# Eight places for the experts' rows, half of them in buffers that the scatter is done with

## The edit

The ring of the experts' rows gets eight places: the four of XG, which stays as large as it was, and the four buffers of XR, whose last scatters ScalarE already waits for before the first row load. The first eight loads are issued together, and the load of turn j + 8 after turn j. The ring's semaphores become eight; the second attention goes on with the first four of them, at counts that follow from the ring's size. The eight semaphores of the last eight weight pairs become four, each shared by two neighbouring pairs, and a turn waits until both pairs of its semaphore have landed.

```diff
-RING = 4
+RING = 8
-AGAIN = 8
+AGAIN = 4
...
-        XG = sb("XG", [128, RING, XT])
+        XG = sb("XG", [128, 4, XT])
+        EXPERT_ROWS = [XG[:, r, :] for r in range(4)] + [XR[:, r, :] for r in range(4)]
...
-                    signal = ld_again[(j - NW) % AGAIN]
+                    signal = ld_again[(j - NW) // 2]
...
-                    last = nc.tensor.transpose(bank[u][:, c * 128:c * 128 + 128], XG[:, j % RING, c * 128:c * 128 + 128],
+                    last = nc.tensor.transpose(bank[u][:, c * 128:c * 128 + 128], EXPERT_ROWS[j % RING][:, c * 128:c * 128 + 128],
...
-                    pe.wait_ge(ld_again[(j - NW) % AGAIN], (j - NW) // AGAIN * 32 + 32)
+                    pe.wait_ge(ld_again[(j - NW) // 2], 64)
...
-                nc.vector.tensor_scalar(SI[:, j:j + 1], XG[:, v, XW:XT], CO[:, C_HALF:C_HALF + 1], None, ALU.add)
+                nc.vector.tensor_scalar(SI[:, j:j + 1], EXPERT_ROWS[v][:, XW:XT], CO[:, C_HALF:C_HALF + 1], None, ALU.add)
...
-                    w = XG[64 * e:64 * e + 64, v, j * 2 + D + e:j * 2 + D + e + 1]
+                    w = EXPERT_ROWS[v][64 * e:64 * e + 64, j * 2 + D + e:j * 2 + D + e + 1]
...
-                nc.scalar.dma_start(XG[:, j % RING, :],
+                nc.scalar.dma_start(EXPERT_ROWS[j % RING],
```

## The program it belongs to

```python
w, sel = jax.lax.top_k(probs, K)                    # K = 8 of E = 64
w = w / jnp.sum(w, axis=-1, keepdims=True)
...
xin = jnp.zeros((E, CAP + 1, Hd)).at[eid, slot].set(x[tok])   # CAP = 64, Hd = 256
inp = xin[:, :CAP]
h = silu(einsum('ech,ehi->eci', inp, wg)) * einsum('ech,ehi->eci', inp, wu)   # I = 96
out = einsum('eci,eih->ech', h, wd)
...
y = zeros((T, Hd)).at[tok].add(out_pad[eid, slot] * w)        # T = 2048
```

## The kernel as it stood

| what | value |
|---|---|
| median of 3 runs | 686.23 us |
| the profiled execution | 690.83 us, its span 689.0 us |
| busy TensorE, VectorE, ScalarE, GpSimd | 555.4, 467.2, 404.7, 363.8 us |
| row loads `XG<-sent` | 32, 160.5 KB each, 3.6 us from issue to landing |
| indirect additions `summed<-OS,SI` | 32, 49.9 us busy on GpSimd |
| first row load issued, last addition started | 337.2 us, 423.8 us |

### One profiled run, no edit

One profiled execution on the slowest core, in us unless ns is written; L12 is line 12 of the kernel. 1 busy time (PEld: TensorE's weight loads), 2 busy tenths in 40 slices (PEclk: granted clock), 3 DMA queues, 4 the chain that ended last, 5 costly groups with the idle time before them and its releaser, 6 DMA issues.

```text
span 689.0 us, 13778 instructions
## 1 busy us (share of the span) xinstructions
PE 555.4 (81%) x4162; PEld 385.1 (56%) x4162; DVE 467.2 (68%) x1380; ACT 404.7 (59%) x1092; POOL 363.8 (53%) x478
## 2 busy tenths in 40 slices
PE   5996889998989999784568993167888889969886
PEld 4885677777767877553434551143555445435554
DVE  1246577778878776645334664197999999859995
ACT  1246776885656666523322441136888888858886
POOL 3410136665655666676334775776776674134441
PEclk9999999999999999897776998558999999989999
DMA  9859999612008140036599886525433300000001
GB/s 330 312 190 222 249 378 302 188 53 74 30 21 251 32 115 15 9 95 182 163 283 245 138 150 119 172 95 157 147 102 116 115 23 12 1 1 24 30 30 38
DMA packets 68418, 89.72 MB, mean 130 GB/s; under 512 B 11443, under 2 KB 57165, under 8 KB 67984
## 3 DMA queue, kind: packets, MB, share of 16 engines
q1 hardware_dynamic: 53008, 74.32, 35.8%
q0 software_dynamic: 10752, 9.51, 7.6%
q10 hardware_dynamic: 4608, 5.26, 2.7%
HBM read 54.78 MB, written 50.02 MB: 152 GB/s over the span
## 4 chain that ended last, share of the span: by engine, by line
POOL 12%; DVE 10%; PE 9%; issue 9%; DMA 7%; ACT 4%; POOLq 1%; DVEq 1%; SPq 0%; ACTq 0%
DMA XG<-sent 5%; POOL NV L1729 4%; PE PS L694 2%; DVE nm L1160 2%; PE PS L709 2%; POOL NV L1730 2%; POOL X L1744 1%; POOL rstd L1652 1%; POOL sent L1668 1%; POOL X L1731 1%; PE PS L679 1%; PE PS L771 1%; ACT P L1550 1%; PE PS L868 1%; DMA summed<-OS,SI 1%
## 5 line engine op out<-in xcount | busy, mean ns | idle before, releaser
L1668 POOL DMA_INDIRECT sent<-XR,where x128 | 135.3, 1057 | 42.5 <-issue 39.5
L1412 ACT ACTIVATE P<-PS,nmx 128x128 f32<-128x128 f32 x256 | 90.9, 379 | 21.8 <-DVE nmx L981 21.8
L1550 ACT ACTIVATE P<-PS 128x512 f32<-128x512 f32 x128 | 72.6, 598 | 13.6 <-PE PS L771 11.8
L1160 DVE TENSOR_REDUCE nm<-PS 128x8 f32<-128x1024 f32 x64 | 77.7, 1215 | 1.9 <-PE PS L753 1.6
L1717 POOL DMA_INDIRECT summed<-OS,SI x32 | 49.9, 1559 | 39.6 <-DVE OS L1133 20.5
L531 PE MATMUL PS<-xnT,NV 128*128 128x128 f32 x512 | 61.4, 279 | 0.8 <-ACT xnT L1399 0.8
L531 PEld LDWEIGHTS PS<-xnT,NV 128*128 128x128 f32 x512 | 60.2, 195 | 2.8 <-issue 1.0
L582 PE MATMUL PS<-NV,MID 128*128 128x256 f32 x256 | 61.4, 384 | 0.0
L1412 ACT ACTIVATION_READ_ACCUMULATOR P<-PS,nmx 128x1 f32 x256 | 55.8, 218 | 0.0
L771 PE MATMUL PS<-WOW 120*128 120x512 bf16 x128 | 47.9, 396 | 6.0 <-ACT P L1550 3.1
L1652 POOL TENSOR_TENSOR rstd<-veps,negroot 128x1 f32<-128x1 f32 x48 | 27.4, 570 | 47.1 <-DVE veps L956 41.5
(11 more groups left out here) (243 smaller groups left out, 1297.9 us busy)
## 6 DMA issues: line engine op xcount, KB each, us to landing
NV<-summed SPq DMA_DIRECT2D x48, 256.0 KB, 3.2
summed<-YS SPq DMA_DIRECT2D x2, 4224.0 KB
sent<-XG SPq DMA_DIRECT2D x1, 5136.0 KB, 33.5
XG<-sent ACTq DMA_DIRECT2D x32, 160.5 KB, 3.6
WOW<-wgu SPq DMA_DIRECT2D x8, 384.0 KB, 4.9
WOW<-turned SPq DMA_DIRECT2D x16, 192.0 KB, 4.3
WOW<-fold SPq DMA_DIRECT2D x3, 992.0 KB, 14.0
FAB<-wgu SPq DMA_DIRECT2D x6, 384.0 KB, 7.7
```

The costliest lines, as they stand in the source:

```text
L1160: nc.vector.tensor_reduce(nm[:, w, j * 8:j * 8 + 8], PS[:, j % 2 * 2:j % 2 * 2 + 2, :].rearrange("p a (k t) -> p (a k) t", t=128), AX.X, A ...
L1412: ins = nc.scalar.activation(P[:, u, h, :], bank[h // 4][:, (h % 4) * 128:(h % 4) * 128 + 128], ACT.Exp, bias=nmx[:, u, h:h + 1], accum_ou ...
L1550: nc.scalar.activation(PE1[:, kv, :], bank[4 + kv % 2], ACT.Exp, scale=SCALE1).then_inc(e_ready, 1)
L1668: nc.gpsimd.indirect_dma_start(sent, bass.IndirectOffsetOnAxis(ap=where[:, r, k:k + 1], axis=0), XR[:, r, :], None, bounds_check=E * CAP - ...
```

## On the chip

Run time stayed within half a per cent, down by 0.44%.

The changed kernel takes 682.72 us (median of 13 runs, 680.46 to 684.64) against 685.71 us for the kernel before beside it (13 runs, 684.69 to 687.81): a ratio of 0.9956, 95% interval 0.9942 to 0.9971, so 3.0 us faster. 10 us were forecast. The profiled executions took 683.76 us after and 690.83 us before; the latter was slower than every one of the 13 timed runs, so the 7 us between the two traces overstate the gain.

The account below looks back on a forecast made before the run. The prediction took TensorE's waits for row loads to hold the experts' stage, which every later stage awaits. From a 17.9 us ceiling it took 7.6 us for crowded turns, leaving 10.3 us saved: 676 us, range 669 to 682.

Parts of the forecast that it names:

- That the change acts on what comes before the last addition, and that a gain there lasts to the end: Experts' stage, about 337 to 428 us: later stages wait for its last addition, so each microsecond saved is saved at the end.
- That the row waits go: Experts' stage: row loads going out eight turns ahead instead of four should remove 9.9 us of TensorE waiting at seven turns.
- The ceiling of 17.9 us: Experts' stage, first to last addition: 31 turns at 1.90 us take 58.9 us instead of 76.8, the most to be saved.
- crowded turns at 2.3 us over about 19 turns, a loss of 7.6 us: Turns while DMA engines are full: 6.3 / 3 = 2.1 us, with sharing 2.3, so 0.4 us each above the ceiling's pace.
- The strongest way to no gain: Experts' stage: additions landing in 8.8 us hold turns at 2.9 us, time about 685 us; within 0.3% was given 0.05.
- The bytes of the weights stay, and faster turns only press them together: Experts' stage, DMA engines full at 282 GB/s from 348 to 360 us: weight traffic is unchanged, only packed into less time.
- The shared semaphores, to which nothing was given: Last eight weight pairs: paired semaphores cover weights loaded some sixteen turns before use, so no gain was counted.

## Review

### Why the prediction was wrong

**Main cause.** The kernel is 3.0 us faster because, with eight places for the rows, TensorE no longer waits for them after the first. It is not 10 us faster because the turns of the experts' stage were then held by the next thing that goes through the same full DMA engines: the additions of the outputs. Up to 380 us they landed in 8.2 us instead of 6.3, with at most three in flight, and kept the first ten turns at 3.1 us each, 31.1 us in all, about as long as in a second execution with four places (31.7 us); most of the gain lies in the 21 turns after them, 39.7 us instead of 42.1. Without the reloads of the last eight weight pairs the same kernel took 673.89 us instead of 682.72; without the row loads after the first eight, 678.66 us. Of the 14.9 us that four places lost in that second execution against turns of 1.90 us, 12.1 us were lost again to that wait.

**That the change acts on what comes before the last addition, and that a gain there lasts to the end: right.** From the start of the last addition to the end of the execution it took 267.0 us before, 265.2 us after, and 264.6 to 266.2 us in the traces of six further kernels, whatever they saved before it.

**That the row waits go: right.** TensorE's waits for rows fell from 14.0 us to the 4.0 us of the first load, and its granted clock from 348 to 380 us rose from 0.74 to 1.00, with every up projection of that stretch at 0.82 us. The size of that rise is one of single executions: a second one with four places had 0.84, and eight places without the shared semaphores had 0.91. Its last down product came 10.9 us earlier. It bought less than it seems, since additions, not matmuls, ended the stage.

**The ceiling of 17.9 us, the most that faster turns could save: about 3 us too high.** It was read from one execution that took 690.83 us, while the 13 timed runs of that kernel lay between 684.69 and 687.81 us. Another profiled execution with four places, in which only the semaphores of the last weight pairs were shared, took 685.55 us, and its additions spanned 73.8 us instead of 76.8. Against 31 turns at 1.90 us, 58.9 us, that leaves 14.9 us.

**The step that failed: crowded turns at 2.3 us over about 19 turns, a loss of 7.6 us.** For this the prediction divided the landing of an addition before the change, 6.3 us, by the three that may be in flight, one for each table, and allowed 0.2 us a turn for sharing. That landing had been measured while row waits held the turns and so also held back the weight loads, each of which waits for a down product. With eight places the loads of the last eight pairs went out between 346.4 and 360.1 us instead of 345.8 and 370.1, and rows ran ahead; the weights' median landing in WOW went from 4.9 to 15.6 us and that of the additions from 6.3 to 8.2 us. The sum also left out the gap between a landing and the start of the next addition to the same table, about 0.9 us: (8.2 + 0.9) / 3 = 3.0 us, and 3.1 were measured. That 2.3 us would have come close at the old landing, (6.3 + 0.9) / 3 = 2.4 us, is luck. The loss was 31.1 - 10 x 1.90 = 12.1 us over ten turns, not 7.6 over nineteen; the turns after them ran at 1.89 us. So 14.9 - 12.1 = 2.8 us, and 3.0 were measured.

The Trainium skill states on its page "DMA: Bandwidth & Descriptors", in the section "Queues, rings and completion order", that each DMA engine takes turns between the queues that have work for it, a packet at a time. The trace agrees as far as it goes: from 348 to 380 us the queues of weights, additions and rows were served in the same stretch, with 55.4%, 26.8% and 24.4% of the engines' time. The order of single packets was not looked at.

**The strongest way to no gain: it named the mechanism.** It had additions that land late hold the crowded turns at about 2.9 us and eat up the whole gain. They did hold them, at 3.1 us. Its time of 685 us was too late, since this lasted for ten turns only and the other 21 did get faster. The misjudgment was to hold it for unlikely: at 6.3 / 3 = 2.1 us against a pace of 1.90 the additions were already the next limit.

**The bytes of the weights stay, and faster turns only press them together: right.** Pulling them apart again brought nothing clear of noise: issuing the eight weight loads over 22 turns instead of eight shortened the first ten turns by 4.0 us and gave most of it back later (681.92 against 682.72 us, not told apart). In this one spacing it is the sum of the transfers that costs.

**The shared semaphores, to which nothing was given: open.** Sharing them in the kernel with four places measured a ratio of 1.0027 (1.0007 to 1.0047), though the medians were 0.45 us apart and no wait for a weight showed. With eight places and a semaphore for each pair the kernel took 682.53 us, 0.2 us less than with shared ones, at a ratio to the kernel before of 0.9931 instead of 0.9956. A cost of some 0.3%, 2 us, is not excluded; it would be a part of what is missing from the forecast, beside the wait for additions.

What a fourth addition in flight would bring was not tried.

### What to carry to other kernels

When an engine waits for a load in a stretch where the DMA engines are full, more places to load ahead may do little but move the wait to the next transfer that shares them, as here for 12.1 of 14.9 us; ask which wait comes second, and take its landing time as one that grows once the first is gone. Count what must go through the DMA engines in the stage: taking bytes out of it gained most here. Leaving out the reload of eight weight pairs gained 7 to 9 us; four more places for rows gained 3.0 us with that reload and 4 to 5 us without it. And read a ceiling from an execution whose time is near the median, or from two.

### What was not expected of the hardware

GpSimd starts the next addition to a table some 0.9 us after the last one has landed (three times in the first ten turns of the changed kernel), though additions that wait for nothing start 0.30 us after the end of the one before.

An indirect, accumulating addition is dear for its bytes. In the changed kernel from 380 to 420 us the additions (q0) moved 2.75 MB in packets that took 64.4% of the engines' 40 us, which is 107 GB/s of that time, while the row loads (q10) moved 1.49 MB in 12.3%, which is 303 GB/s. Whether the indexing or the accumulation costs it is not shown.

```profile
q0 software_dynamic: 3018, 2.75, 64.4%
q10 hardware_dynamic: 1307, 1.49, 12.3%
```
